# One load order on SyncE, w0's low part on VectorE, batch 0's product last and kept in PSUM, output transfers issued by GpSimd: a conditional residual kernel on one core

## What was changed

- SP issues all loads, in one order: the condition with the three parameter columns in one transfer, w1s 0, w0 0, w1s 1, w0 1, w1s 2, w1s 3, w0 2, w0 3, wm, b2, then w2 as before. ScalarE issues none.
- w0's low part is subtracted on VectorE (w0_low), before r_low of the same chunk; GpSimd makes its 16 small copies (perm) in that place. In the first product the order is (0, 0), (1, 0), (0, 1), and the small products between move one step.
- The first product is that of batch 1, the fifth that of batch 0 (ORDER). The fifth has its rank part added in its own banks; ScalarE and VectorE read the high and low part of batch 0's operand straight from PSUM, with no evacuation. Batch 1 is now the one repaired by fix_first, its last two chunks in the main loop. Products are stored one slot lower (base[b - 1]).
- d_spread moves behind r_low(1, 3) and its use on TensorE to after chunk 1 of product 1; three w2 units follow chunk 0 of product 1 (two before), two follow chunk 0 of product 3 (three before).
- GpSimd issues the output transfers (store), in order, between its mask products.
- ScalarE squares w1s 0 before w0_high(0) and makes w0's and x's casts in a slightly different order.

```diff
+ORDER = (1, 2, 3, 4, 0, 5, 6, 7)
+W2_AFTER = {(1, 0): 3, (1, 2): 3, (2, 0): 3, (2, 2): 3, (3, 0): 2, (3, 1): 1, (3, 2): 1}
...
-            sp.dma_start(cond[:], condT).then_inc(cond_loaded, 16)
-            for kc in range(KC):
+            sp.dma_start(cond_prm[:], condp).then_inc(cond_loaded, 16)
+            sp.dma_start(w1s[:, 0], w1n[:, 0]).then_inc(w1_loaded[0], 16)
+            sp.dma_start(w0raw[:, 0], w0T[:, 0]).then_inc(w0_loaded[0], 16)
+            sp.dma_start(w1s[:, 1], w1n[:, 1]).then_inc(w1_loaded[1], 16)
+            sp.dma_start(w0raw[:, 1], w0T[:, 1]).then_inc(w0_loaded[1], 16)
+            for kc in range(2, KC):
                 sp.dma_start(w1s[:, kc], w1n[:, kc]).then_inc(w1_loaded[kc], 16)
+            for kc in range(2, KC):
+                sp.dma_start(w0raw[:, kc], w0T[:, kc]).then_inc(w0_loaded[kc], 16)
             sp.dma_start(wms, wm).then_inc(wm_loaded, 16)
+            sp.dma_start(b2s, b2q).then_inc(b2_loaded, 16)
...
-            for kc in range(KC):
-                pool.wait_ge(w0_hi, kc + 1)
-                nc.gpsimd.tensor_tensor(w0s[:, 1, kc], w0raw[:, kc], w0s[:, 0, kc].bitcast(F32),
-                                        ALU.subtract).then_inc(w0_lo, 1)
...
+            def store(b, h, o):
+                n = main_tile(b, h, o)
+                m = (b * HALVES + h) * 2 + o // 2
+                alone = m == B * KC - 1
+                if o % 2 == 1 or alone:
+                    part = slice(o % 2, o % 2 + 1) if alone else slice(0, 2)
+                    pool.wait_ge(bank_free, n + 1 - KC)
+                    nc.gpsimd.dma_start(out[b, h, o // 2, :, part],
+                                        pairs[:, m % PAIRS, part]).then_inc(stored[m % PAIRS], 16)
...
+                if b >= 2:
+                    for h in range(HALVES):
+                        for o in range(KC):
+                            store(b - 2, h, o)
...
+            w1_square(0)
             w0_high(0)
             r_high(0, 0)
             act.wait_ge(ln_step, 5)
             nc.scalar.activation(lns[:, 12, 0:B], lns[:, 2, 0:B], ACT.Sqrt).then_inc(ln_root, 1)
-            w1_square(0)
+            w1_square(1)
...
             def q_high(b, cc):
-                if b < STORED:
-                    act.wait_ge(p_summed, b * KC + cc + 1)
-                    src = base[:, b, cc, :]
+                if b == 0:
+                    act.wait_ge(tile_done, EARLY - KC + cc + 1)
+                    src = tiles[cc][:]
+                elif b < STORED:
+                    act.wait_ge(p_summed, keep(b, cc))
+                    src = base[:, b - 1, cc, :]
...
-            x_high(0, 0, 0)
             act.wait_ge(c_step, 1)
...
+            x_high(0, 0, 0)
             x_high(0, 0, 1)
             for cc in range(KC):
                 q_high(0, cc)
-            evacuate_base(4)
...
-                alone = m == B * KC - 1
-                if o % 2 == 1 or alone:
...
-                    nc.scalar.dma_start(out[b, h, o // 2, :, part],
-                                        pairs[:, m % PAIRS, part]).then_inc(stored[m % PAIRS], 16)
...
+            def w0_low(kc):
+                dve.wait_ge(w0_hi, kc + 1)
+                nc.vector.tensor_tensor(w0s[:, 1, kc], w0raw[:, kc], w0s[:, 0, kc].bitcast(F32),
+                                        ALU.subtract).then_inc(w0_lo, 1)
...
             fix_first(0)
-            fix_first(1)
             r_low(4, 3)
...
             def p_sum(b, cc):
...
+                if b == ORDER[0]:
+                    if cc >= 2:
+                        fix_first(cc)
                     dve.wait_ge(first_fixed, 3 * cc + 3)
...
-                    for u, v in ((0, 0), (0, 1), (1, 0)):
+                    for u, v in ((0, 0), (1, 0), (0, 1)):
...
-                elif kc == 2:
...
-                    pe.wait_ge(first_fixed, 3 * KC)
-                    for cc in range(KC):
-                        rank_tile(0, cc)
-
-            base_tiles(4, with_chain)
+            for kc in range(KC):
+                pe.wait_ge(r_lo, 4 * KC + kc + 1)
+                if kc == KC - 1:
+                    pe.wait_ge(squared, 4)
...
+                    if kc == KC - 1:
+                        rank_tile(0, cc, start=False).then_inc(tile_done, 1)
...
-                        pe.wait_ge(bank_free, n + 1 - BANKS)
+                        if n >= EARLY + BANKS:
+                            pe.wait_ge(bank_free, n + 1 - 2 * BANKS)
+                        else:
+                            pe.wait_ge(p_lo, o + 1)
```

More of the change, by code:

```diff
@@ L162, in x_unit, with keep @@
             return (b * HALVES + h) * 2 + cp
-        def rank_bank(b, cc):
-            return (aux[0], aux[1], spare, acc2)[cc] if b == 0 else aux[cc % 2]
+        def keep(b, cc):
+            return (b - 1) * KC + cc + 1
         def rs_free(engine, b, kc):
@@ L522, in _ @@
             r_scale(0, 3)
+            w0_low(3)
             r_low(0, 3)
@@ L536, in _ @@
             r_low(1, 0)
-            for kc in range(KC):
-                nc.vector.tensor_scalar(d_spread[:, kc], ident[:], dinv[:, 0, kc:kc + 1], None,
-                                        ALU.mult).then_inc(spread_ready, 1)
             r_scale(1, 2)
@@ L622, in q_low @@
                 dve.wait_ge(p_hi, b * KC + cc + 1)
-                src = base[:, b, cc, :] if b < STORED else aux[cc % 2][:]
+                src = tiles[cc][:] if b == 0 else base[:, b - 1, cc, :] if b < STORED else aux[cc % 2][:]
                 nc.vector.tensor_tensor(qs[:, b % 2, 1, cc], src, qs[:, b % 2, 0, cc].bitcast(F32),
                                         ALU.subtract).then_inc(p_lo, 1)
-            p_sum(0, 0)
-            p_sum(0, 1)
-            q_low(0, 0)
-            p_sum(0, 2)
-            q_low(0, 1)
-            p_sum(0, 3)
-            q_low(0, 2)
-            q_low(0, 3)
+            for cc in range(KC):
+                q_low(0, cc)
             for b in range(B):
@@ L729, in aux_free @@
             def aux_free(b, cc):
-                n = b * KC + cc
+                n = keep(b, cc) - 1
                 if n >= 2:
-                    pe.wait_ge(p_summed if n - 2 < EARLY else p_lo, n - 1)
+                    pe.wait_ge(*((p_summed, n - 1) if n - 2 < keep(STORED, 0) - 1 else (p_lo, KC + n - 1)))
             def rank_tile(b, cc, start=True):
                 pe.wait_ge(amk_ready, b + 1)
-                nc.tensor.matmul(rank_bank(b, cc)[:], amk[:, b % 2, cc * P:(cc + 1) * P], csq[:, b // 4], start=start,
-                                 stop=True).then_inc(ac_done, 1)
+                return nc.tensor.matmul((aux[cc % 2] if b else tiles[cc])[:], amk[:, b % 2, cc * P:(cc + 1) * P],
+                                        csq[:, b // 4], start=start, stop=True)
             def late_base(b):
@@ L818, in with_chain @@
                     permute(aux[0], 3, csp)
-                elif kc == 2:
+            for kc in range(KC):
+                pe.wait_ge(r_lo, 4 * KC + kc + 1)
+                if kc == KC - 1:
                     pe.wait_ge(squared, 4)
-                    pe.wait_ge(first_fixed, 3 * KC)
-                    for cc in range(KC):
-                        rank_tile(0, cc)
-            base_tiles(4, with_chain)
+                for cc in range(KC):
+                    if kc == 0:
+                        pe.wait_ge(bank_free, 3 * KC + cc + 1)
+                    cols = slice(cc * P, (cc + 1) * P)
+                    for u, v in ((0, 0), (0, 1), (1, 0)):
+                        last = nc.tensor.matmul(tiles[cc][:], w0s[:, u, kc, cols], rs[:, kc, v],
+                                                start=kc == 0 and (u, v) == (0, 0), stop=False)
+                    if kc == KC - 1:
+                        rank_tile(0, cc, start=False).then_inc(tile_done, 1)
+                    elif cc == KC - 1:
+                        last.then_inc(r_used, 1)
+                with_chain(kc)
             for b in range(B):
@@ L869 @@
         "xT": x,
-        "condT": chunked(a["cond_1024"].T),
+        "condp": np.concatenate([chunked(a["cond_1024"].T).reshape(P, -1)]
+                                + [columns(a["L0_cond_" + k]) for k in ("b1", "ln_g", "ln_b")], axis=1),
         "w0T": chunked(a["L0_cond_base_layer"].T),
```

91 lines of the change are left out of this document (43 added, 48 removed).

## The computation

```python
ae = layernorm(cond) * ln_g + ln_b                       # 8 x 512
h  = gelu(ae @ w1 + b1);  xw = h @ w2 + b2               # 512 x 8192
x_a, x_b = xw split, each reshaped to (8, 512, 8)
layer = base_layer + einsum('bdr,bkr->bdk', x_a, x_b)    # rank 8 per batch
x = 2 * x + x @ layer                                    # first residual layer
ys = cond * 512**-0.5
d  = rsqrt(ys**2 @ weight**2 + 1e-8)
x = x + ((x * ys) @ weight) * d                          # second residual layer
```

## The kernel as it stood

| | us |
|---|---|
| runs of the kernel before (3) | 320.16 to 321.87, median 321.2 |
| the profiled execution | 320.93 |
| its span, first to last instruction | 318.9 |
| outside the span | 2.03 |
| TensorE busy in the span | 305.3 |
| mean granted TensorE clock | 0.989 of full |

### Its profile

How to read it: one execution, slowest core, us unless ns; L and a number is a source line. 1 busy time by engine, 2 the same in 40 slices (tenths; PEclk the granted TensorE clock), 3 DMA queues, 4 the chain that set the end, 5 groups by cost and what they waited for, 6 DMA issues and landing times.

```text
span 318.9 us, 3702 instructions
## 1 busy us (share of the span) xinstructions
PE 305.3 (96%) x1442; PEld 236.6 (74%) x1442; DVE 138.5 (43%) x229; ACT 134.1 (42%) x205; POOL 24.1 (8%) x41
## 2 busy tenths in 40 slices
PE   7895999999987999999999999999999999999995
PEld 7563655555665888888888888888888888888884
DVE  3778224243797452561362365523271409131300
ACT  3454132222556363374275275514452445243521
POOL 4350000000051010010010100001000000000000
PEclk9998999999998999999999999999999999999999
DMA  7990379993012436636545565502551155106313
GB/s 203 417 411 32 136 288 377 372 407 136 0 68 66 173 131 211 211 132 199 198 157 185 187 207 192 195 0 85 184 198 61 66 198 199 66 6 194 132 66 132
DMA packets 13728, 54.81 MB, mean 172 GB/s; under 512 B 2048, under 2 KB 2048, under 8 KB 11408
## 3 DMA queue, kind: packets, MB, share of 16 engines
q1 hardware_dynamic: 7920, 36.72, 33.0%
q10 hardware_dynamic: 5792, 17.87, 14.0%
HBM read 37.80 MB, written 16.78 MB: 171 GB/s over the span
## 4 chain that ended last, share of the span: by engine, by line
PE 88%; DMA 4%; DVE 3%; issue 2%; ACT 1%; ACTq 1%; DVEq 0%
PE tile L840 55%; PE tile L720 14%; PE aux L747 10%; PE acc L688 5%; DMA base<-in_w0T 4%; PE aux L737 2%; DVE rs L482 1%; PE aux L803 1%; ACTq L267 0%; DVE rtmp L470 0%; PE acc L777 0%; PE spare L781 0%; DVE rtmp L477 0%; ACT xs L332 0%; ACTq L265 0%
## 5 line engine op out<-in xcount | busy, mean ns | idle before, releaser
L840 PE MATMUL tile<-xs,qs 128*128 128x512 f32 x768 | 179.0, 392 | 2.2 <-issue 2.2
L840 PEld LDWEIGHTS tile<-xs,qs 128*128 128x128 f32 x768 | 145.2, 189 | 32.9 <-issue 2.6
L375 ACT ACTIVATE stream<-tile,dts 128x512 f32<-128x512 f32 x64 | 44.0, 688 | 77.4 <-PE tile L840 77.4
L581 DVE TENSOR_TENSOR xs<-xr,xs 128x1024 fp32r<-128x1024 f32 x32 | 39.0, 1225 | 67.2 <-ACT xs L332 66.6
L720 PE MATMUL tile<-rs,w0s 128*128 128x512 f32 x192 | 48.1, 404 | 3.7 <-ACT base L286 3.7
L720 PEld LDWEIGHTS tile<-rs,w0s 128*128 128x128 f32 x192 | 36.1, 192 | 17.6 <-issue 10.0
L281 ACT CAST rs<-rtmp 128x512 fp32r<-128x512 f32 x32 | 19.9, 621 | 40.3 <-PE tile L720 30.1
L482 DVE TENSOR_TENSOR rs<-rtmp,rs 128x512 fp32r<-128x512 f32 x32 | 23.4, 730 | 30.2 <-ACT rs L281 29.9
L332 ACT CAST xs<-xr 128x1024 fp32r<-128x1024 f32 x32 | 33.3, 1048 | 5.1 <-ACT stream L375 5.1
L747 PE MATMUL aux<-rs,w0s 128*128 128x512 f32 x144 | 34.9, 391 | 0.0
L747 PEld LDWEIGHTS aux<-rs,w0s 128*128 128x128 f32 x144 | 26.8, 188 | 6.2 <-DVE rs L482 0.6
(11 more groups left out here) (107 smaller groups left out, 107.2 us busy)
## 6 DMA issues: line engine op xcount, KB each, us to landing
xr<-in_xT SPq DMA_DIRECT2D x32, 512.0 KB, 3.7
out<-stream ACTq DMA_DIRECT2D x31, 512.0 KB, 2.7
stream<-in_w2u SPq DMA_DIRECT2D x13, 1024.0 KB, 6.5
xr<-in_w2u SPq DMA_DIRECT2D x3, 1024.0 KB, 8.1
base<-in_w0T ACTq DMA_DIRECT2D x4, 256.0 KB, 8.1
w1s<-in_w1n SPq DMA_DIRECT2D x4, 256.0 KB, 5.7
base<-in_wm SPq DMA_DIRECT2D x1, 1024.0 KB, 9.1
base<-in_w0n SPq DMA_DIRECT2D x1, 1024.0 KB, 11.5
```

Of the source, the lines that this page charges most:

```text
L375: nc.scalar.activation(pairs[:, m % PAIRS, o % 2], tiles[n % BANKS][:], ACT.Copy, scale=dts[:, b, o:o + 1]).then_inc(bank_free, 1)
L581: nc.vector.tensor_tensor(xs[:, h, 1, 2 * cp:2 * cp + 2, :], xr[:, cp], xs[:, h, 0, 2 * cp:2 * cp + 2, :].bitcast(F32), ALU.subtract).then ...
L840: last = nc.tensor.matmul(tiles[n % BANKS][:], qs[:, b % 2, u, cc, cols], xs[:, h, v, cc], start=cc == 0 and (u, v) == (0, 0), stop=cc == ...
```

## Forecast, written ahead of the run

TensorE, busy 305.3 of 318.9 us, bounds the kernel, with idling in the opening and before the main loop. 318.9 - 4.9 - 1.8 - 3.9 - 1.85 + 0.9 = 307.35, with 2.03 outside the span 309.4; range 306.5 to 315.0.

## Measured

Faster: a run takes 3.4% less time than it did.

| | us |
|---|---|
| changed kernel, 4 executions | 309.79 to 310.06, median 309.89 |
| kernel before, 4 executions | 319.95 to 321.87, median 320.68 |
| ratio | 0.9661, 95% interval 0.9627 to 0.9694 |
| profiled execution, its span, its granted clock | 309.80, 307.9, 0.998 |

The page of the changed kernel: span, busy time by engine, and GpSimd's two costly groups, the output transfers (L264) and the mask product (L277).

The account below looks back on a forecast made before the run.

Parts of the forecast that it names:

- The opening's size: Start to base product 1: restart at about 23.0 instead of 27.89 us, a gain of 4.9 us.
- TensorE covers it: Opening: TensorE's work per chunk hides VectorE's 2.8 us more for w0's low part; without cover, up to 2.8 us lost.
- the hold of L508 by GpSimd: Opening: a 128 x 8 instruction took 1.31 us during GpSimd's w0 subtraction; its removal is a gain, not sized.
- The wait for the copy: First product: TensorE waits for ScalarE's copy of the sums for d, estimated at 0.6 us against 0.35 before.
- the small copies on GpSimd: Opening: GpSimd's 16 copies fall on VectorE's layernorm steps and cost 0.25 us, bounds 0 and 1.3.
- The first matmul: Opening: starts at 6.9 us, 7.57 less VectorE's 0.65 wait for the first w1s chunk.
- The middle: Chunk 1 of the fifth product to the main loop: nothing waits, main loop starts at 96.55, a gain of 3.9 us.
- The clock: After the restart and at the main loop's start: no half clock, gains of 1.8 and 1.85 us.
- The end: Last output transfer, issued by GpSimd: 0.9 us lost, bounds 0 and 1.4.
- the held late products: Rival: GpSimd's issues hold VectorE 1.1 us in each of three late products, +3.3, 312.7 us; chance 0.10.
- The sign of being wrong: Anywhere GpSimd issues output transfers: VectorE's instructions getting longer would show the forecast wrong; no size given.
- The slow queue: Rival: GpSimd can't keep up with the outputs, slower from 6.7 us per issue, 331.5 us at 7; chance 0.03.

Follow-up runs that it names:

- e3: The changed kernel with d_spread back between r_low(1, 0) and r_scale(1, 2): 311.32 us.
- e5: The changed kernel with w0's low part on GpSimd again, the new order of the first product kept: 312.05 us.
- e4: The changed kernel with w0's four chunks and b2 loaded by ScalarE's queue again, the other weights on SyncE's: 311.61 us.
- e11: The kernel before with w0's low part on VectorE and the first product's new order, loads untouched: 319.50 us, ratio 0.9981.
- e6: The kernel before with the opening's changes alone, batch 0 still first and outputs still on ScalarE: 313.06 us.
- e2: The changed kernel with only the last two output transfers issued by ScalarE, the other 31 by GpSimd: 308.30 us.
- e7: The changed kernel with each output transfer cut in four, so 132 issues on GpSimd instead of 33: 312.58 us.

## Afterwards

### Why the prediction came out right

The forecast was 309.4, the result 309.89; four of the five terms are within 0.3 us of the trace.

- **The opening's size** was right (4.9, measured 5.20): from the end of the first small layer to the restart the traces agree step by step, d_spread's removal included (e3: 0.7 for 0.87). The step "TensorE covers it" held as well: TensorE is busy 13.91 of 14.0 us beside VectorE's longer part. **What the gain is made of was told in part only.** The sum names the hold of L508 by GpSimd as a gain and gives it no number; e5 shows that 2.1 us of the opening hang on the move of w0's low part, because the holds would make VectorE the pace. e4 gives 0.8 us to the single queue. The early issue of w0's chunks 2 and 3, which e4 keeps, is needed too: with the loads as before the same move gains 0.85 us, which can't be told from nothing (e11), where the whole opening gains 7.65 (e6). No run undoes that early issue alone, nor the new order of ScalarE's steps, so their shares stay open.
- **The wait for the copy** was estimated at 0.6 and the small copies on GpSimd at 0.25. TensorE waited at most 0.19 for it (0.35 before), and VectorE's small steps beside the copies took 0.25 to 0.29 instead of 0.2: both small, both on the safe side. The first matmul came at 7.27, not 6.9, as w0 0 landed at 5.6.
- **The middle** was right (3.9, measured 3.80), with no wait between the fifth product and the main loop and the margins as worked out.
- **The clock**: both terms have the size forecast (1.8 and 1.85, measured 1.74 and 1.96 in this pair of executions). The reason given, that a gap of 2.16 is enough and one of 1.5 is not, doesn't stand as a rule: e3, e5 and e11 kept 1.00 after gaps of 2.17, 2.15 and 2.14, the kernel before and e6 fell after 2.16 and 2.1, and before the first product e3 fell after 1.51. So that both terms came out in this pair is luck in part: the half clock at the main loop might have been absent from the trace of before. What holds is that the changed kernel has one such gap instead of two, and a shorter one, and that none of the profiled executions with this opening falls at the restart. The median of before already holds a mixture of executions, so the gain of the median is a little less than that of the profiled pair.
- **The end** is the term that was mis-sized: 0.9 forecast, 1.70 measured, above the upper bound of 1.4. The bound took in only the issuing instruction (and the 1.70 of rows 9 in it is a mean; the longest mask product took 2.1, which would have made the bound 1.8). The traces of the changed kernel and of e2 part the loss: 0.27 us before the issue, 0.3 more until the landing, 1.15 of the program's end waiting for GpSimd's closing DRAIN, which the prediction did not have at all. The Trainium skill (DMA: Bandwidth & Descriptors, Latency and other measured facts) gives about 1 us to the first byte for a transfer issued by GpSimd and 0.6 for one from the hardware path, so an estimate of 0.4 more. The landing, 0.3 us later here, fits that; the whole loss is four times as much, for the reason just given.
- **The rivals**: the held late products did not come (no r_scale above 0.49 us, no wait of TensorE there), and e7, with 132 issues, shows that an issue holds no instruction of VectorE. The sign of being wrong, that VectorE's instructions get longer when GpSimd issues, came in a form that costs nothing: the issues put the mask product beside the subtraction for x (1.67 us instead of 1.23, five times). By the rule of the Trainium skill (SBUF — State Buffer, Who interferes with whom) VectorE and GpSimd block each other fully on their shared ports. e5 agrees, with 1.32 us for an instruction of 128 x 8. Beside the mask product the subtraction for x lost 0.44 us of the 1.46 that were left of it, so there it was not blocked fully. The slow queue didn't come: an issue takes 0.55 us, against the 6.7 it would have needed.

### What to carry to other kernels

A subtraction moved from GpSimd to VectorE is not only its own time there: count what VectorE loses while GpSimd works beside it, since that can be more (here 3.6 us against 2.8). It pays only once the loads are early enough. Don't let GpSimd issue the last output transfer of a kernel: its closing DRAIN ended 3.7 us after that issue began, and the program's end waited for it. ScalarE, which makes the data, did it without loss (SyncE wasn't tried); which queue carried the others didn't matter. Where a kernel's executions differ by 1 to 2 us, read the granted clock of each before explaining a difference, and undo parts of a change one by one before saying which carried it.

### What the runs showed that I had not expected

- The same gap before the main loop is followed by 1.20 GHz in one execution (the kernel before, 12 matmuls in 4.57 us) and by 2.4 in another (e11, 2.97 us). The executions of the kernel before at mean clocks of 0.989 and 0.995 are 1.9 us apart in the median.
- The changed kernel's first product hangs on one chunk that lands at 5.6 us after the start, in the other traces of this opening at 5.2 to 6.9; in e3's profiled execution, where it lands 0.9 us later, TensorE's idling in front of the first product grows to 1.5 us and the next 4 us run at a mean clock of 0.57 (2.5 us above that run's lowest). Longer warm-up matmuls there were not tried.
- A 512 KB output cut in four doesn't make GpSimd's issue shorter: each piece keeps it busy 0.70 us, the whole one 0.55.
- The end of the program can wait for an engine that has issued a transfer, after the transfer has landed: 1.15 us here.
